# Which fc2 groups run as two matmuls, and the order of two small steps, in a fused attention-pool and FFN kernel

### What does this kernel compute?

```python
# x: (16, 512, 512); per batch a masked softmax pooling, then a layer norm and an FFN on the pooled rows
attn_in = jnp.tanh(jnp.einsum('bsd,da->bsa', hidden, W1) + b1)
scores = jnp.einsum('bsa,a->bs', attn_in, v)
# mask by the batch's type: prefix, postfix or all but itself
p = jax.nn.softmax(masked_scores, axis=-1)
pooled = jnp.einsum('bjl,bld->bjd', p, hidden) / cnt[..., None]
...
h = (pooled - mu) * jax.lax.rsqrt(var + EPS) * ln_gamma + ln_beta
w1 = _dequant(fc1_q, fc1_scales, G)      # (512, 2048), a scale per 128 rows and column
y = jax.nn.silu(h @ w1 + fc1_bias)
w2 = _dequant(fc2_q, fc2_scales, G)      # (2048, 512)
z = y @ w2 + fc2_bias
return x + pooled + 0.5 * z
```

### Which lines change?

Five blocks of fc2 still run as two matmuls, but they are now 5, 8, 9, 10 and 11 in place of 0, 1, 3, 9 and 10. The reciprocal root and the normalisation of the next batch stand in slot 16, directly behind the last row statistics, not behind slot 17's `split_y`. In ScalarE's program the high part of an odd block of y (every fourth slot) stands behind that slot's pooling steps, not ahead of them. In the first batch the units of the weights follow the new blocks: the high and low parts of blocks 0 and 1 are now made, before the first `ffn` and in slot 0, and GpSimd's first bias waits for the first h and not for ten blocks of fc2.

```diff
-    UNITS2 = ((0, 1), (1, 2), (2, 3), (3, 4), (4, 6), (6, 8), (8, 9), (9, 11), (11, 12), (12, 16))
-    WHOLE = (0, 1, 3, 9, 10)
+    UNITS2 = ((0, 1), (1, 2), (2, 4), (4, 5), (5, 6), (6, 8), (8, 10), (10, 12), (12, 16))
+    WHOLE = (5, 8, 9, 10, 11)
...
-    SEGMENTS = ((2, 3, 3), (4, 9, 9))
+    SEGMENTS = ((0, 5, 5), (6, 8, 8))
...
-                    15: [("LN", 2)], 16: [("LN", 3)], 17: [("RSTD", 0), ("H", 0)]}
+                    15: [("LN", 2)], 16: [("LN", 3), ("RSTD", 0), ("H", 0)]}
...
-        DVE_LATE = {0: [("D2", 2), ("D1", 4)], 1: [("D2", 3)], 3: [("L2", 2), ("D2", 4)], 4: [("D1", 6)], 6: [("L2", 4)],
-                    7: [("D1", 8)], 8: [("D2", 6)], 10: [("L2", 6)], 11: [("D1", 10)], 12: [("D2", 8)], 14: [("L2", 8)],
-                    15: [("D2", 9), ("D1", 12)], 18: [("D2", 11)], 19: [("D2", 12)], 20: [("L2", 11)], 22: [("L2", 12)]}
-        ACT_LATE = {1: [("W2", 2)], 4: [("W2", 4)], 9: [("W2", 6)], 13: [("W2", 8)], 19: [("W2", 11)], 20: [("W2", 12)]}
+        DVE_LATE = {0: [("L2", 1), ("D1", 4)], 1: [("D2", 2)], 3: [("L2", 2)], 4: [("D1", 6), ("D2", 4)], 5: [("D2", 5)], 6: [("L2", 4)],
+                    7: [("D1", 8)], 8: [("D2", 6)], 10: [("L2", 6)], 11: [("D1", 10)], 12: [("D2", 8)],
+                    15: [("D1", 12), ("D2", 10)], 19: [("D2", 12)], 22: [("L2", 12)]}
+        ACT_LATE = {2: [("W2", 2)], 5: [("W2", 4)], 9: [("W2", 6)], 20: [("W2", 12)]}
...
-                    pool.wait_ge(fc2_done, 10)
+                    pool.wait_ge(hT_done, ND)
...
+                    for ahead, name, n in cond_steps(b, i, ACT_PLAN, ACT_TURN, ACT_MOVED):
+                        steps[name](b + ahead, n)
                     if i % 4 == 0:
                         y_hi_part(b, i // 2 + 1)
-                    for ahead, name, n in cond_steps(b, i, ACT_PLAN, ACT_TURN, ACT_MOVED):
-                        steps[name](b + ahead, n)
...
             y_hi_part(0, 0)
+            for k0 in (0, 1):
+                w2_hi_part(k0)
...
             split_y(0, 0)
+            w2_lo_part(0)
             ffn(0, 0)
```

### What did one profiled run look like?

The page is one execution under the profiler, slowest core; times in us unless marked ns, Lnnn a source line. Parts: engine busy times, 40 slices in busy tenths (PEclk is TensorE's granted clock), DMA queues, the critical chain, the costliest instruction groups (busy, mean ns, idle before and its releaser), DMA issues.

```text
span 1391.7 us, 20257 instructions
## 1 busy us (share of the span) xinstructions
PE 1305.3 (94%) x5923; PEld 1011.3 (73%) x5923; DVE 1032.2 (74%) x1999; ACT 1022.9 (74%) x1661; POOL 199.1 (14%) x164
## 2 busy tenths in 40 slices
PE   7887999999999999999999999999999999999998
PEld 5665777677776768777676777768777677776787
DVE  6899776868768686777868768686877868768643
ACT  3675777777777777777777777777777777777775
POOL 4005011030200203011030201203011030201200
PEclk9999999999999999999999999999999999999999
DMA  7841103131140312303131140312213131140100
GB/s 245 236 151 31 61 16 61 46 61 61 22 102 1 61 61 42 82 16 61 46 61 63 24 99 1 62 62 44 79 16 70 39 61 61 26 97 1 31 31 31
DMA packets 272987, 84.28 MB, mean 61 GB/s; under 512 B 248778, under 2 KB 249444, under 8 KB 272356
## 3 DMA queue, kind: packets, MB, share of 16 engines
q1 hardware_dynamic: 272208, 82.70, 24.7%
q10 hardware_dynamic: 660, 0.08, 0.0%
HBM read 51.21 MB, written 16.85 MB: 49 GB/s over the span
## 4 chain that ended last, share of the span: by engine, by line
PE 50%; DVE 27%; SPq 10%; issue 6%; ACT 4%; DMA 3%; ACTq 0%; DVEq 0%
SPq L440 10%; PE z_ps L1208 10%; PE z_ps L1211 9%; PE y_ps L1179 8%; PE z_ps L1210 8%; PE y_ps L1180 8%; DVE z_ps L971 4%; DVE y_lo L962 3%; DVE scratch L918 2%; DMA h_cols<-scratch 2%; DVE h_rows L925 2%; ACT y_hi L566 2%; DVE scratch L837 1%; DVE scratch L838 1%; ACT y_ps L655 1%
## 5 line engine op out<-in xcount | busy, mean ns | idle before, releaser
L655 ACT ACTIVATE y_ps<-y_ps,ratio 128x512 f32<-128x512 f32 x768 | 474.8, 657 | 200.8 <-PE y_ps L1180 196.6
L1208 PE MATMUL z_ps<-w_hi,y_hi 128*128 128x512 f32 x1024 | 420.1, 410 | 64.3 <-DVE y_lo L962 33.3
L1179 PE MATMUL y_ps<-hT_hi,w 128*128 128x512 f32 x1016 | 399.6, 393 | 2.3 <-ACT y_ps L655 1.2
L1211 PE MATMUL z_ps<-w_hi,y_lo 128*128 128x512 f32 x1024 | 400.5, 391 | 0.0
L1180 PE MATMUL y_ps<-hT_lo,w 128*128 128x512 f32 x1016 | 397.0, 391 | 0.0
L962 DVE TENSOR_TENSOR y_lo<-y_f,y_hi 128x512 fp32r<-128x512 f32 x256 | 177.7, 694 | 173.4 <-ACT y_hi L566 173.4
L1208 PEld LDWEIGHTS z_ps<-w_hi,y_hi 128*128 128x128 f32 x1024 | 192.5, 188 | 154.7 <-DVE y_lo L962 49.2
L1210 PE MATMUL z_ps<-w_lo,y_hi 128*128 128x512 f32 x704 | 275.6, 391 | 0.0
L649 ACT ACTIVATE y_f<-y_ps,vec_cols,mant 128x512 f32<-128x512 f32 x256 | 188.4, 776 | 111.0 <-PE y_ps L1180 88.2
L1179 PEld LDWEIGHTS y_ps<-hT_hi,w 128*128 128x128 f32 x1016 | 191.4, 188 | 52.3 <-ACT y_ps L655 6.1
L1211 PEld LDWEIGHTS z_ps<-w_hi,y_lo 128*128 128x128 f32 x1024 | 192.9, 188 | 42.9 <-issue 3.6
(11 more groups left out here) (209 smaller groups left out, 1174.3 us busy)
## 6 DMA issues: line engine op xcount, KB each, us to landing
x<-in_x_dram SPq DMA_DIRECT2D x64, 256.0 KB, 3.4
out_dram<-x SPq DMA_DIRECT2D x64, 256.0 KB, 2.4
x_cols<-in_x_dram SPq DMA_DIRECT2D x240, 64.0 KB, 2.1
h_cols<-scratch SPq DMA_DIRECT2D x224, 64.0 KB, 2.1
fc_codes<-in_L_ffn_fc_q_dram SPq DMA_DIRECT2D x8, 1024.0 KB, 12.9
fc_scaled<-units_dram SPq DMA_DIRECT2D x4, 1024.0 KB, 17.3
e<-powers_dram SPq DMA_DIRECT2D x3, 1024.0 KB, 15.4
h_rows<-powers_dram SPq DMA_DIRECT2D x1, 1024.0 KB, 11.6
```

What stands on the lines that cost most here:

```text
L655: nc.scalar.activation(y_ps[k % 2][:], y_ps[k % 2][:], ACT.Copy, scale=ratio[:, c * NF + k:c * NF + k + 1]).then_inc(scaled, 1)
L1179: mm(o, w, hT_hi[:, c, :], start=(c == 0), stop=False, skip_group_check=True)
L1208: mm(z_ps[r][:], y_hi[k % 2][:, rows], w2_hi[:, k, :], start=(k == 0), stop=False, skip_group_check=True)
L1211: last = mm(z_ps[r][:], y_lo[k % 2][:, rows], w2_hi[:, k, :], start=False, stop=(k == NF - 1 or k in WHOLE), skip_group_check=True)
```

### How fast was the old version?

| what | value |
|---|---|
| median of 3 runs | 1392.96 us |
| the profiled execution's own time | 1393.47 us |
| its span in the profile | 1391.7 us |
| granted TensorE clock, mean | 0.991 |
| TensorE matmul busy | 1305.3 us (94%), 5923 matmuls |
| VectorE busy | 1032.2 us (74%) |
| ScalarE busy | 1022.9 us (74%) |
| GpSimd busy | 199.1 us (14%) |

### Faster or slower?

Faster: a run takes 1.7% less time than it did.

The changed kernel takes 1369.51 us, the median of 3 runs (1367.41 to 1370.34), against 1392.96 us before: a ratio of 0.983, 95% interval 0.9808 to 0.9852. It is faster, as forecast, but by half as much: 23 us for 47. The profiled execution took 1367.41 us with a span of 1365.6 us.

The account below looks back on a forecast made before the run. TensorE was taken to bound the steady batches, with its matmul count unchanged. Net about 3 us a batch over some 14 batches, 42 us, and the first batch's gain made 47 us together: 1346 us, range 1328 to 1368.

Parts of the forecast that it names:

- The main cause of the gain: Rescales of blocks 0, 1 and 3 leave VectorE's scans, maxima and arguments; TensorE's waits there go, about 4.2 us a batch.
- The wait behind the slot 24 transposes: TensorE's second wait for y, behind transposes waiting for the moved h, goes as h leaves about 2.8 us earlier: some 1.3 us.
- A new wait of 1.9 us in slot 18: Split and first rescale of block 8 follow root and normalisation, later than TensorE wants them: some 1.9 us a batch lost.
- A new wait of 1.1 us for the low part of h: In slot 28 the odd y comes later, so fc1 waits for the low part of h: about 1.1 us a batch lost.
- The first step that failed: TensorE's weight loads wait about 5.8 us a batch for y and rescaled rows; about 4.2 us of it goes.
- The second, and the larger one: Across a steady batch, only two waits are new, with no others counted: net gain about 3 us a batch.
- The third: In the first batch, a wait of 7 us for the ratios goes and more weight parts cost about 2 us.
- The half microsecond from the next projection's operand: In slot 0 the next projection's operand is rounded earlier, gaining about 0.5 us a batch.
- The strongest way to the other side: Block 8's late split and rescale delay eight short slots by 0.7 us each, 5.6 us a batch: about 1424 us; slower 0.04.

### Why was the prediction half right?

The forecast was 1346 us, 47 us less than before, with a range to 1368; the kernel took 1369.5 us, 23 us less. Each wait that was named did go or come as told, and the sizes of the new ones were right; the gains were put too high, in the batches and in the first batch, and waits that the change laid bare were not counted.

**The main cause of the gain.** The rescales of the two-matmul blocks left the slots in which VectorE does scans, maxima and arguments. Three waits of TensorE in slots 5, 6 and 8, together 3.4 us a batch by the start times of its matmuls, are gone. With only the order of the small steps changed and the old blocks kept, the kernel took 1387.8 us of 1393.3; so the blocks are the larger part. They need the earlier root, though: with the new blocks and the root still in slot 17 it took 1411.7 us, and TensorE waited 3.6 us a batch in slot 19.

**The wait behind the slot 24 transposes goes, some 1.3 us.** Right: 1.26 us, since h leaves earlier. It came back, with 1.02 us, where the normalisation alone was put one slot later.

**A new wait of 1.9 us in slot 18, since root and normalisation stand ahead of block 8's rescale.** Right: 2.06 us. With block 6 or block 0 as the fifth block in place of 8, and the odd y first again, 0.4 us was left there, and the time fell to 1330.9 and 1335.7 us, from 1360.1 us with block 8. Some of that fall is the clock's: with block 8 the profiled execution had four stretches at half clock behind this wait, with 6 or 0 none.

**A new wait of 1.1 us for the low part of h, since the odd y is rounded later in slot 28.** Right: 1.12 us, and gone with the old order in that slot alone (1361.3 us).

**The first step that failed: about 5.8 us a batch of waits, of which 4.2 us go with the old blocks.** The sizes were read from the idle time of the weight load, 63.4 us in 900 us. The row of the matmuls themselves has 39.1 us for the same waits:

```profile
PE z_ps L1208 <- DVE y_lo L962: 22.3, 21, 1.3
...
PE z_ps L1208 <- DVE z_ps L971: 16.8, 22, 1.4
```

Of the weight load's 42 waits for rescaled rows some twenty are in slot 20, where the matmuls' row shows none. By the distance of matmul starts the three waits of slots 5, 6 and 8 cost 3.4 us and those of slot 20 0.3, so 3.7 us and not 4.2; with the two others 5.5 us went and not 6.0.

**The second, and the larger one: that the waits left behind stay as they were.** The waits in slots 6 and 8 had covered two table loads of ScalarE for the exponentials. With them gone, fc1 waits for ScalarE in slots 9 and 11, some 0.6 us a batch. With the old blocks and only the order of the small steps changed, where these waits stay, fc1 isn't late there. With the exponentials replaced by the identity the kernel with the odd y first took 1351.3 us for 1360.1, 9 us less, and the waits of slots 9 and 11 were gone. Another 0.2 us of waiting for ScalarE came in slot 28; that is not the loads, since it is there without exponentials and with the old blocks too, and it was gone where the wait behind the transposes had come back. A wait of 0.14 us in slot 12 was not forecast either.

So by start times 5.5 us went and 4.1 us came (2.06, 1.12, 0.74 and 0.14): 1.4 us a batch, and 1.45 us by the length of the batches (83.33 to 81.88 us), for 3 us forecast.

**The third: that the first batch gains 5 us, by a wait of 7 us for the ratios that goes.** By the first matmul of fc2 in the second batch, at 157.0 us for 158.1, it gained 1.1 us. TensorE's wait for rescaled rows in the first batch, 7.0 us before, did not go: 4.0 us of it were left, since root and normalisation stand ahead of a rescale there in both kernels. And fc2 began 1.6 us later, for about 2 forecast. Of the 26 us between the spans, the second batch gave 4.3 us (the kernel before has a wait of 2.51 us and a fall of the clock in it), and the 13 after it 20.6.

**The half microsecond from the next projection's operand, `u_rows`, rounded earlier in slot 0.** The wait went, but the size came out right by some luck: with block 0 at three matmuls TensorE comes to that projection later, and that does it alone, as the reorder does alone with the old blocks. With the odd y first in every slot the wait stayed away, and the kernel was 9 us faster than with the change, so that reorder is a loss beside the new blocks. With block 0 at two matmuls again and the odd y first, the wait was back, at 0.4 us.

**The strongest way to the other side, that the late rescale pushes on through the short slots.** It didn't: by the start times after, TensorE waited for no rescale behind slot 18.

What stays open is how much the clock took from the timed runs of the changed kernel: its profiled execution shows no fall in the steady batches, and it was the fastest of the three runs, with a mean granted clock of 0.996 against 0.988 and 0.992.

### What carries over to other kernels?

Price a wait of a pipelined matmul stream by the distance between starts, not by the idle time of the weight load, and before counting a wait as won, look which engine was also late there and hidden by it. Where an in-order engine serves several consumers, place the extra work (here the rescales, four in two slots) where that engine idles, and check what stands ahead of it in program order: one block of five in the wrong slots cost 24 to 29 us of 1360, falls of the clock included. A wait of two microseconds in an otherwise dense stream can cost nearly twice its length in the batches in which the clock falls behind it.

### What did the runs show of the hardware beyond what was expected?

An idle time of 1.64 us of TensorE (2.03 us from start to start) was followed in 5 steady batches of one execution by about 3.4 us at a granted clock of 0.50, and in another execution, with the same wait, by none; each fall cost 1.4 to 2.2 us. Two more kernels with this wait had four falls and eight. With block 0 or 6 in place of block 8, and so without that wait, no fall shows in the steady part; the kernel before, whose waits from 400 us on are at most 1.7 us from start to start, had one early, at 227 us, behind a wait of 2.51 us.

VectorE's subtractions of two SBUF operands took 0.69 us alone and 1.36 to 1.66 us where they began with 0.8 us or more still to go of one of GpSimd's residual additions on SBUF (a split of x in the trace before at 612.59 us, one of y after at 599.67 us); both ended about 0.55 us behind the addition. The rescales, with one operand in PSUM, kept 0.69 us where they began during GpSimd's additions of the bias, which are on SBUF too.
